# Row numbers of the last phase cast in one instruction ahead of it, and its 128 gathers written out with fixed columns

**Profiler page.** One profiled execution on the slowest core, in us unless ns is written; L12 is line 12 of the kernel. 1 busy time (PEld: TensorE's weight loads), 2 busy tenths in 40 slices (PEclk: granted clock), 3 DMA queues, 4 the chain that ended last, 5 costly groups with the idle time before them and its releaser, 6 DMA issues.

```text
span 2509.5 us, 52799 instructions
## 1 busy us (share of the span) xinstructions
PE 2046.0 (82%) x16352; PEld 1602.9 (64%) x16353; DVE 1506.5 (60%) x4591; ACT 1070.6 (43%) x2276; POOL 1110.6 (44%) x1595
## 2 busy tenths in 40 slices
PE   4999999999965999999938889898888849997000
PEld 3777777777754777787826666666666638786000
DVE  3677777777762444444436878888877624443333
ACT  2555555555532333333325555555555513332000
POOL 1455555555556000000065777777776341000766
PEclk9999999999987999999969999999999969999555
DMA  5222222222226444444443333333333144444555
GB/s 202 62 75 79 77 78 80 81 80 72 81 85 148 151 146 150 150 149 149 147 158 117 100 98 104 106 104 102 97 97 96 48 93 150 150 149 134 173 177 168
DMA packets 206441, 292.77 MB, mean 117 GB/s; under 512 B 34229, under 2 KB 155319, under 8 KB 205879
## 3 DMA queue, kind: packets, MB, share of 16 engines
q1 hardware_dynamic: 164199, 185.12, 23.0%
q0 software_dynamic: 37584, 102.81, 13.2%
q10 hardware_dynamic: 4608, 4.20, 1.2%
HBM read 155.69 MB, written 136.33 MB: 116 GB/s over the span
## 4 chain that ended last, share of the span: by engine, by line
PE 50%; DVE 18%; issue 9%; DMA 8%; POOL 7%; ACT 4%; SPq 3%; DVEq 0%; POOLq 0%; ACTq 0%
PE ps L1434 16%; PE ps L1442 7%; DVE mx L927 6%; PE ps L1447 4%; DMA mrow<-mrowd 3%; DVE XL L892 3%; PE ps L1286 3%; POOL xsort L558 3%; PE ps L1370 3%; PE ps L1379 3%; PE ps L1308 3%; POOL ygath L614 3%; PE ps L1320 2%; PE ps L1453 2%; ACT W L762 2%
## 5 line engine op out<-in xcount | busy, mean ns | idle before, releaser
L1434 PE MATMUL ps<-wgu,ygath 128*128 x1664 | 441.3, 388 | 27.9 <-issue 23.0
L558 POOL DMA_INDIRECT xsort<-xn,xidx x384 | 385.0, 1003 | 134.9 <-issue 132.7
L614 POOL DMA_INDIRECT ygath<-ysort,yidx x384 | 373.5, 973 | 152.1 <-issue 94.5
L1174 DVE TENSOR_TENSOR ygath<-ygath,ps 128x128 f32<-128x128 f32 x416 | 119.6, 288 | 442.2 <-ACT ygath L841 442.2
L927 DVE TENSOR_REDUCE mx<-ps 128x16 f32<-128x1920 f32 x128 | 275.2, 2150 | 156.4 <-PE ps L1286 156.1
L1434 PEld LDWEIGHTS ps<-wgu,ygath 128*128 128x128 f32 x1664 | 285.3, 191 | 74.4 <-issue 52.3
L606 POOL CAST yidx<-rows_of 128x8 uint32 (+1 forms) x64 | 12.4, 194 | 685.2 <-SPq L297 680.1
L845 ACT ACTIVATE ygath<-ps 128x256 f32<-128x256 f32 x416 | 159.4, 383 | 231.3 <-PE ps L1447 231.2
L1370 PE MATMUL ps<-W,wsgu 128*128 128x256 f32 x1024 | 252.8, 391 | 0.8 <-ACT th L781 0.8
L1442 PE MATMUL ps<-wd,ygath 128*128 x832 | 248.1, 380 | 2.8 <-DVE ygath L1186 2.8
L841 ACT ACTIVATE ygath<-ps 128x128 f32<-128x128 f32 x416 | 115.3, 277 | 302.2 <-PE ps L1434 302.2
(11 more groups left out here) (174 smaller groups left out, 3880.0 us busy)
## 6 DMA issues: line engine op xcount, KB each, us to landing
ygath<-xsort SPq DMA_DIRECT2D x416, 128.0 KB, 2.1
ysort<-ygath SPq DMA_DIRECT2D x208, 256.0 KB, 2.3
based<-XO SPq DMA_DIRECT2D x64, 256.0 KB, 2.1
XB<-in_x SPq DMA_DIRECT2D x32, 256.0 KB
wgu<-in_wgu SPq DMA_DIRECT2D x2, 4096.0 KB, 14.2
XB<-based SPq DMA_DIRECT2D x32, 256.0 KB
X<-based SPq DMA_DIRECT2D x32, 256.0 KB
out_x<-X SPq DMA_DIRECT2D x32, 256.0 KB, 2.2
```

The source lines that it names most:

```text
L558: e.indirect_dma_start(out=xsort, in_=xn2[s][:, t, :], in_offset=None, out_offset=bass.IndirectOffsetOnAxis(ap=xidx[s][:, t * 4 + k:t * 4 ...
L614: e.indirect_dma_start(out=ygath[s][:, t * 4 + k, :], out_offset=None, in_=ysort, in_offset=bass.IndirectOffsetOnAxis(ap=yidx[s][:, t * 4 ...
L1434: mm = e.matmul(ps[:, 2 + h, 0:2 * F], xtT[h][:, c, :], wgu[:, bass.ds(x * (DC * 2 * F) + c * 2 * F, 2 * F)], start=(c == 0), stop=(c == D ...
```

**Starting point.**

- median of three runs: 2508.7 us
- lowest and highest: 2508.01, 2512.95 us
- the profiled execution: 2511.34 us
- its span in the trace: 2509.5 us
- last phase in the span, from the barrier on: 2313.7 to 2509.5 us
- PE, DVE, ACT, POOL busy, share of the span: 82%, 60%, 43%, 44%
- indirect DMAs of POOL (scatters and gathers): 768, of which 128 in the last phase

**Reference program.**

```python
probs = jax.nn.softmax(xf @ Wr, axis=-1)
topk_p, topk_i = jax.lax.top_k(probs, K)          # K = 2
cw = jnp.zeros((T, n_exp), x.dtype).at[jnp.arange(T)[:, None], topk_i].add(topk_p)
def step(acc, ew):
    wg, wu, wd, c = ew
    y = jax.nn.silu(xf @ wg) * (xf @ wu) @ wd
    return (acc + y * c[:, None], None)
...
return (routed + shared).reshape(b, s, d)
```

**Patch.** A new tile `yall` (128 x 256 integers) is filled by one cast of all row numbers, in the expert phase of layer 1, behind `all_rows`. In the last phase POOL casts nothing; the 16 iterations and two halves are written out instead of looped, and each gather takes its row numbers from a fixed column of `yall`. The waits for `fin[s]` stay, the waits for the cast and the empty instruction go.

```diff
+        yall = sb("yall", [P, B * QT * 4], U32)
...
                 all_rows()
                 if L == 0:
                     pack_weights1()
+                else:
+                    link(e.tensor_copy(yall[:], rows_of[:, 0:B, :].rearrange("p b t -> p (b t)")))
                 end_phase(e, 2 * L + 2)
-            for s in range(2):
-                find_rows(s, 0, NIT)
-                gather(1, s, range(QT))
-            with e.Fori(1, NIT) as u:
+            for u in range(NIT):
                 for s in range(2):
-
-                    e.wait_ge(fin[s], u)
-                    find_rows(s, u, NIT + u)
-                    gather(1, s, range(QT))
+                    if u:
+                        e.wait_ge(fin[s], u)
+                    for t in range(QT):
+                        for k in range(TOPK[1]):
+                            c = (u * 2 + s) * QT * 4 + t * 4 + k
+                            e.indirect_dma_start(
+                                out=ygath[s][:, t * 4 + k, :], out_offset=None, in_=ysort,
+                                in_offset=bass.IndirectOffsetOnAxis(ap=yall[:, c:c + 1], axis=0),
+                            ).then_inc(sig["ga", s], 16)
```

**Effect.** Run time went down by 0.59%.

The changed kernel took 2498.0 us in the median of 19 runs (2487.3 to 2505.7); the kernel before, run beside it, took 2512.95 in as many (2503.9 to 2522.5), 4 us more than its first three runs had shown. The ratio is 0.9941 (95% interval 0.9926 to 0.9955), that is 14.8 us less (11 to 19). The forecast was 10.5 us less. That the median lies within 0.2 us of the number on record is chance: the base was 4.25 us too low, and the gain 4.3 us too small.

A forecast was written before the change was run, and what follows sets the result against it. Two close limits were seen, POOL's queue (22.8 us per two iterations) and the chain over X's load (23.35). Seven turns at 1.18 us (8.3) plus 1.3 and 0.9 gave 10.5 us off 2508.7: 2498.2 us, range 2491 to 2506.

The forecast's parts named there:

- Which limit binds after the change: Last phase: the chain over the load of X binds at 22.17 us per two iterations; POOL alone would need 20.2.
- Rival A: Last phase: POOL was the only bound, so every cast's 0.66 us is paid back; 20.7 us gained, 2488.0 us; chance 8%.
- What the new profile should show: Last phase: no casts, 0.30 us gaps across most half boundaries, POOL waiting for DVE 12 to 17 us, turns of 22.2 us.
- The cast ahead of the second half: POOL, last phase, where it had not waited for DVE: the cast's 0.66 us go whole if a met wait costs nothing.
- rival B: Half boundaries: the cast goes but the slow restart behind a wait stays; only 3.8 us gained, 2504.9 us; chance 13%.
- The late start: From DVE's end to POOL's first gather behind a wait that ends late: 1.13 us becomes 0.61, bounds 0.33 to 0.91.
- The other parts of a turn: Two-iteration chain: 5.50 us from last gather until half 1 is added up, 6.98 until half 0 is done, both unchanged.
- The start: Ahead of the first turn: the first gather gains its cast (0.2 us), the second half its 0.66; 0.9 us together.
- the last iteration: End of the last phase: it follows without a wait and gains two casts, 1.3 us.
- The cast of all row numbers: One 128 x 256 cast behind `all_rows`: about 0.40 us, hidden in POOL's 230.8 us idle time; cost on the path 0.
- C, the code does not arrive: Written-out gathers: code fetched too late stops POOL, 1.93 us per stop; 16 stops make it 20.4 us slower, 2529.1; chance 6%.
- D, the landings eat it: Last phase: faster gathers meet loads and stores of X more often, leaving 2.4 us of gain, 2506.3 us; chance 9%.

**Why the prediction was right, point by point.**

- *Which limit binds after the change*: right. The two kernels with early loads of X (down by 5.7 and 3.5 us) and the one with X[0] second (up by 13.5) show the chain in both kernels, and how close to POOL it lies. Rival A, POOL alone, is out.
- *What the new profile should show*: the cast and the gaps of 0.30 us came as forecast, the rhythm did not. The prediction had one wait of POOL for DVE in each turn of two iterations, some 2 us long, 12 to 17 in all, and as few waits of DVE for X. There were 10 waits of POOL from 0.76 to 1.46 us, 10.9 in all, and 11 of DVE for X. 6 of the 9 steps between POOL's waits are one iteration long, as here:

```profile
2391.20 0.94 POOL L692 DMA_INDIRECT ygath<-ysort,yall  x1 [1.20 <-DVE X L897]
...
2402.14 0.94 POOL L692 DMA_INDIRECT ygath<-ysort,yall  x1 [1.24 <-DVE X L897]
...
2412.97 0.94 POOL L692 DMA_INDIRECT ygath<-ysort,yall  x1 [1.09 <-DVE X L897]
...
2423.90 0.94 POOL L692 DMA_INDIRECT ygath<-ysort,yall  x1 [1.24 <-DVE X L897]
```

  That the rhythm breaks up, so that the load of X binds in each iteration, stands in the prediction as a sign that the forecast falls. The sign came in a part of the phase, and the forecast did not fall by it. The gathers of one iteration wait, over the load of X, for those of two iterations earlier; so even and odd iterations are two chains of like length, and either one or both can hold POOL up. Two steps of one iteration, 2412.97 - 2391.20 = 21.77 us, are about as long as one of two, 2358.84 - 2337.60 = 21.24.
- *The cast ahead of the second half, 0.66 us whole*: right in size (1.92 became 1.25), and so was the assumption that a met wait costs a gather nothing; rival B is out. What the 0.66 consists of was not told by the cast's row: the cast is 0.06 of it, its wait with the empty instruction 0.60.
- *The late start, 0.61 us, bounds 0.33 to 0.91*: wrong, too high. It is 0.26 to 0.27, under my lower bound. I had taken the gap between two gathers as the least that a start needs; but a gather that stands ready behind its wait starts sooner than that after the release. The term was mis-sized by 0.34 to 0.35 in each late turn, 2.3 us over the 7 turns.
- *The other parts of a turn, kept at 5.50 and 6.98 us*: in the turn read above they are 5.29 and 6.63. What the mean turn is follows from first and last: POOL's timeline of the kernel before has the last gather of iteration 0 at 2324.38 and that of iteration 14 at 2490.09,

```profile
2324.38 0.95 POOL L614 DMA_INDIRECT ygath<-ysort,yidx  x1 [0.30 <-issue]
...
2490.09 1.00 POOL L614 DMA_INDIRECT ygath<-ysort,yidx  x1 [0.30 <-issue]
```

  and the kernel after has them at

```profile
2324.91 0.95 POOL L692 DMA_INDIRECT ygath<-ysort,yall  x1 [0.30 <-issue]
...
2476.84 0.95 POOL L692 DMA_INDIRECT ygath<-ysort,yall  x1 [0.30 <-issue]
```

  165.7 us became 151.9: 13.8 less, where the prediction had 7 x 1.18 = 8.3. With the long gap taken out of both (1.93 and 1.65) a turn went from 23.40 to 21.47, and not to 22.17.

  Taken apart by the timelines of POOL and VectorE, the seven turns of the kernel after have these means: 5.22 us from the last gather until half 1 is added up (5.50 forecast), 7.07 until half 0 is added up (6.98), 0.28 until the next first gather (0.61), and 8.89 from there to the last gather without the long gap (9.08). So of the 0.70 us, 0.33 are the late start, 0.28 the landing of the last gather and 0.19 the gathers themselves. The part with the load of X was 0.09 longer than forecast: the turn shown above has a short load, others have a slow one:

```profile
2363.14 4.34 DMA X<-based
```

  Why some loads of X take 3.6 us and others 4.3, and why the last gather landed sooner, no run shows. POOL's pause is not the reason for the short load of the turn shown: the load has landed by 2356.55, and POOL pauses only from 2358.84 - 1.09 = 2357.75 on.
- *The start, 0.9 us, and the last iteration, 1.3*: the start gained 10.68 - 9.28 = 1.4 us (barrier to the last gather of iteration 0), as the first gather too starts 0.28 us behind the barrier; the last iteration 11.43 - 10.15 = 1.28, from the last gathers of iteration 14 above to those of iteration 15, before and after:

```profile
2501.52 0.95 POOL L614 DMA_INDIRECT ygath<-ysort,yidx  x1 [0.30 <-issue]
```

```profile
2486.99 0.94 POOL L692 DMA_INDIRECT ygath<-ysort,yall  x1 [0.30 <-issue]
```
- *The cast of all row numbers, 0.40 us in POOL's idle time*: right. It ran 230 us ahead of the barrier's release:

```profile
2085.17 0.40 POOL L683 CAST yall<-rows_of 128x256 uint32<-128x256 f32 x1
```

- *C, the code does not arrive*: not seen. Between 2330 and 2490 us no instruction packet was moved in the kernel after (its queues there, as the earlier trace rows), and the written-out kernel with its casts stands at 0.9995. The Trainium skill's rule on branches (Runtime: NRT & Kernel Launch, Instruction fetch mechanics) gave nothing to gain here either, as the earlier trace rows had let expect.

```profile
q0 software_dynamic: 5664, 15.47, 35.4%
q1 hardware_dynamic: 8523, 15.53, 28.0%
```

- *D, the landings eat it*: out as a sum, as the turn got shorter than forecast. A part of it is there: where VectorE waited for X, it began half 0 5.4 us or more behind the end of half 1 in 4 of 11 cases in the kernel after and in 1 of 8 in the kernel before, where 4.5 to 5.1 is the rule in both.

**What to carry to other kernels.**

Price a small instruction by the step between its neighbours with and without it, and split that price before you remove the instruction: here the wait for its own result, with the empty instruction behind it, was nine tenths of it, and issuing the cast one half earlier wins more than half of the gain with the loop left as it is. When an engine looks saturated, count how often it still waits: a few short waits at a fixed rhythm can be a second chain with little slack, and in this kernel the gain ended there. The next step here was not in the engine at all but in the order of a queue of DMAs, where a load stood behind a store that it did not need.

**What the runs showed of the hardware that I had not expected.**

The one long gap between indirect DMAs comes at the same count in every kernel: it stands ahead of the 114th of the last phase, which is the 754th of the program. In all ten traces others of 1.8 to 2.1 us stand ahead of the program's numbers 114, 226 and 370. The gap ahead of the 754th is 2.23 us in the kernel before. In the changed kernel it is 1.95, behind a wait of 0.77; in the changed kernel with X loaded early, where POOL does not wait ahead of it, 3.17 (2.87 in the second run); and with X[0] second, where POOL had waited 2.89 us one gather earlier, only 0.42:

```profile
2469.34 0.94 POOL L692 DMA_INDIRECT ygath<-ysort,yall  x1 [1.95 <-issue]
```

```profile
2468.71 0.94 POOL L700 DMA_INDIRECT ygath<-ysort,yall  x1 [3.17 <-issue]
```

```profile
2474.72 0.95 POOL L692 DMA_INDIRECT ygath<-ysort,yall  x1 [0.42 <-issue]
```

Between these ends it does not go evenly with POOL's pause: with the empty instruction put back it is 2.24 us behind a wait of 1.26, with unwaited casts 2.35 behind none. It comes 148 to 168 us behind the barrier, so not at a fixed time; but as every kernel issues the same DMAs in the same order, the count and the place in the program can't be told apart here. A wait for earlier ones to drain would fit it; what it waits for no run shows. Since looped and written-out kernels have it at the same gather, the 1.93 us by which I priced a stop of rival C were most likely no fetch of code.
